# Messages kept by node instead of by representative edge, and the claims moved to the second node pass

## The diff under test

The message table gets a row for each node instead of one for each edge: messages are scatter-added at dst, so no winner is needed before the second edge stage. The table is zeroed group by group within the first node pass. The third edge stage gathers the messages by dst with POOL instead of reading them in plain order with SP. In the statistics each edge counts with a share, 1 / (number of edges with this dst), which comes as a third column of the per-node factors. Claims and winners are now issued by POOL in the second node pass, two per group: claims in the first 49 groups, winner reads in the last 49; the indices of the final rows are computed from them on VectorE ahead of the last stage.

```diff
-        msg_tab = dram("msg_tab", [EDGES + 2 * P, D])
+        msg_tab = dram("msg_tab", [N + 2 * P, D])
...
-        node_tab = dram("node_tab", [G * NG, 2])
+        node_tab = dram("node_tab", [G * NG, 3])
...
             def pace(n):
 
-                if n % 4 == 0 and n // 4 > 3:
-                    pool.wait_ge(p1["x1"].sem, 2 * (n // 4 - 3))
-
-            def claim_step(s):
+                if n % 2 == 0 and n // 2 > 3:
+                    pool.wait_ge(p1["x1"].sem, 2 * (n // 2 - 3))
+
+            def node_step(s):
                 t = s.k
-                if t == 0:
-                    pool.wait_ge(pre["prepared"].sem, 1)
-                    pool.wait_ge(pre["claim_cleared"].sem, 16)
-                    pool.wait_ge(p1["x1"].sem, 2)
-                pace(3 * t)
-                landed(pool, claim_out, s, 1)
-                pool.indirect_dma_start(claim_tab, rows_of(idx3[:, 0, t:t + 1]), edge_i[:, t:t + 1],
-                                        None).then_inc(claim_out[0].sem, 16)
-                if t == 0:
-                    pool.wait_ge(pre["dinv_out"].sem, 16)
                 for i in range(2):
-                    pace(3 * t + 1 + i)
-                    pool.indirect_dma_start(node_edge[:, t, i, :], None, node_tab, rows_of(idx3[:, i + 1, t:t + 1])
+                    pace(2 * t + i)
+                    pool.indirect_dma_start(node_edge[:, t, i, :], None, node_tab, rows_of(idx2[:, i, t:t + 1])
                                             ).then_inc(node_in[0].sem, 16)
...
-            def winner_step(s):
-                t = s.k
-                pace(3 * T + t)
-                pool.indirect_dma_start(winner_i[:, t:t + 1], None, claim_tab, rows_of(idx3[:, 1, t:t + 1])
-                                        ).then_inc(win_in[0].sem, 16)
...
             def e3_step(s):
                 if s.live():
-                    gather(e3_got, s, 1, x1_tab, e3_free)
+                    done(pool, e3["relu"], s, 4)
+                    landed(pool, ex_out, s, 4)
+                    gather(e3_got, s, 0, x1_tab, xg)
+                if s.k == 2:
+                    all_landed(pool, e2_out, S, dmas=2)
+                if s.live(2):
+                    done(pool, e3["m_turned"], s, 6)
+                    gather(msg_got, s, 0, msg_tab, msg_in, 2)
...
             def p2_step(s):
+                if s.live():
+                    for t in (2 * s.k, 2 * s.k + 1):
+                        if t < T:
+                            if t > 0:
+                                pool.wait_ge(claim_out[0].sem, 16 * t)
+                            pool.indirect_dma_start(claim_tab, rows_of(claim_idx[:, t:t + 1]), edge_i[:, t:t + 1],
+                                                    None).then_inc(claim_out[0].sem, 16)
+                        else:
+                            if t == T:
+                                pool.wait_ge(claim_out[0].sem, 16 * T)
+                            pool.indirect_dma_start(winner_i[:, t - T:t - T + 1], None, claim_tab,
+                                                    rows_of(idx2[:, 0, t - T:t - T + 1])).then_inc(win_in[0].sem, 16)
                 if s.live(1):
                     done(pool, p2["relu"], s, 1)
...
-            run_groups(pool, 1, p2_step)
+            run_written_out(G, 1, p2_step, XS)
...
-            pool.wait_ge(e3["lead"].sem, 1)
+            pool.wait_ge(f["ends"].sem, 5)
...
                     rows, n = group(x1_groups, s, 4)
                     sp.dma_start(rows, x1b[0:n, s.slot(4, 2), :]).then_inc(x1_out[s.slot(4, 2)].sem, 16)
+                    rows, n = group(msg_groups, s, 4)
+                    sp.dma_start(rows, zeros[0:n, :]).then_inc(pre["cleared"].sem, 16)
...
-                    done(sp, e3["m_turned"], s, 4)
-                    sp.dma_start(msg_in[:, s.slot(0, 4)].rearrange("p a d -> p (a d)"),
-                                 msg_rows[:, bass.ds(s.at() * (2 * D), 2 * D)]
-                                 ).then_inc(msg_got[s.slot(0, 4)].sem, 16)
...
-                if s.live():
-                    n = 2 * D
-                    sp.dma_start(m[:, bass.ds(s.at() * n, n)], zeros[:, 0:n]).then_inc(pre["cleared"].sem, 16)
...
+            dve.wait_ge(win_in[0].sem, 16 * T)
+            one = Chain(dve, f["ends"])
+            one(v.tensor_copy(winner[:], winner_i[:]))
+            one(v.tensor_tensor(final_f[:], winner[:], edge_no[:], ALU.is_equal))
+            one(v.tensor_tensor(winner[:], final_f[:], valid[:], ALU.mult))
+            one(v.scalar_tensor_tensor(out=final_f[:], in0=dst_f[:], scalar=-float(NOWHERE), in1=winner[:],
+                                       op0=ALU.add, op1=ALU.mult))
+            one.mark(v.tensor_scalar(final_idx[:], final_f[:], float(NOWHERE), None, ALU.add))
```

More of the change, by code:

```diff
@@ L29 @@
 ROW = D + 1
-EDGES = P * T
 EPS = 1e-5
@@ L72, in run, with run_written_out @@
         body(Step(s // unroll, s % unroll, s, n, unroll))
-def run_written_out(n, skew, body):
+def run_written_out(n, skew, body, unroll=4):
     for s in range(n + skew):
-        body(Step(s // 4, s % 4, s, n, 4))
+        body(Step(s // unroll, s % unroll, s, n, unroll))
 def run_groups(eng, skew, body):
@@ L177, in build @@
         iota_h = sb("iota_h", [P, G * J], F16)
-        trash_i = sb("trash_i", [P, 2, 2], I32)
-        trash = sb("trash", [P, 2, 2])
+        trash_i = sb("trash_i", [P, 2], I32)
+        trash = sb("trash", [P, 2])
         edge_i = sb("edge_i", [P, T], I32)
         edge_no = sb("edge_no", [P, T])
+        claim_idx = sb("claim_idx", [P, T], I32)
         winner_i = sb("winner_i", [P, T], I32)
@@ L186, in build @@
         node_ok = sb("node_ok", [P, G * J])
-        zeros = sb("zeros", [P, 2 * D])
+        zeros = sb("zeros", [P, J * D])
         w_sb = sb("w_sb", [P, 2, D])
@@ L203, in build @@
         g_b = sb("g_b", [P, 3, C])
-        idx3 = sb("idx3", [P, 3, T], I32)
+        idx2 = sb("idx2", [P, 2, T], I32)
         src_c = sb("src_c", [P, T])
@@ L211, in build @@
         src_delta = sb("src_delta", [P, T])
-        win_delta = sb("win_delta", [P, T])
+        dst_delta = sb("dst_delta", [P, T])
         int_a = sb("int_a", [P, T], I32)
@@ L216, in build @@
         last_in_pair = sb("last_in_pair", [P, T])
-        node_edge = sb("node_edge", [P, T, 2, 2])
+        node_edge = sb("node_edge", [P, T, 2, 3])
         final_idx = sb("final_idx", [P, T], I32)
@@ L221, in build @@
         deg = sb("deg", [P, G * J])
-        of_node = sb("of_node", [P, G * J, 2])
+        of_node = sb("of_node", [P, G * J, 3])
         dinv2 = sb("dinv2", [P, G * J])
@@ L266, in build @@
         osb = sb("osb", [P, 2, 2, 2 * D])
-        lead_f = sb("lead_f", [P, T])
-        lead = sb("lead", [P, T])
-        lead_now = sb("lead_now", [P, 4, 2])
+        final_f = sb("final_f", [P, T])
+        share = sb("share", [P, T])
+        share_now = sb("share_now", [P, 4, 2])
         g_sb = sb("g_sb", [P, 2, C + 1])
@@ L303, in build @@
         w_in, b_in = hb[:, 0, 0:2, :], hb[0:3, 0, 2, :]
-        x_groups, out_groups, x1_groups = groups(x), groups(out), groups(x1_tab)
+        x_groups, out_groups, x1_groups, msg_groups = (groups(t) for t in (x, out, x1_tab, msg_tab))
         def group(table, s, d=0):
@@ L318, in build @@
         edge_loads, loads, mlp_loads = [], [], []
[L320 to L324, removed]
+        for col, e in ((0, dst), (1, src)):
+            edge_loads += [(idx2[0:P - 16, col, :], e[0:(P - 16) * T].rearrange("(p t) -> p t", t=T)),
+                      (idx2[P - 16:P - 1, col, :], e[(P - 16) * T:(P - 1) * T].rearrange("(p t) -> p t", t=T)),
+                      (idx2[P - 1:P, col, 0:LASTP], e[(P - 1) * T:E].rearrange("(p t) -> p t", p=1)),
+                      (idx2[P - 1:P, col, LASTP:T], e[E - PAD:E].rearrange("(p t) -> p t", p=1))]
         for to, e, w in ((ea16_sb, ea16, R), (ea4_sb[:].rearrange("p t r -> p (t r)"), ea4, 4)):
@@ L342, in build @@
         EDGES_LOADED = 16 * len(edge_loads)
-        CLEARED = 16 * (S + 2)
-        pre = named("pre", "dve_chain consts edges mlp inputs prepared b3 claim_cleared cleared deg root dinv dinv_out")
+        CLEARED = 16 * (G + 2)
+        pre = named("pre", "dve_chain consts edges mlp inputs b3 claim_cleared claim_ready cleared deg root dinv dinv_out")
         cnt = named("cnt", "rbf onehot counted turned0 act0 layer1 act1 layer2 act2 layer3 act3 layer4 weights")
@@ L350, in build @@
                          "relu2 gram")
-        x_in, x1_out, claim_out, node_in, win_in = (sems("x_in", XS), sems("x1_out", 2), sems("claim_out", 1), sems("node_in", 1),
-                                                   sems("win_in", 1))
+        x_in, x1_out, node_in = sems("x_in", XS), sems("x1_out", 2), sems("node_in", 1)
+        claim_out, win_in = sems("claim_out", 1), sems("win_in", 1)
         e1 = named("e1", "own others chain_a chain_b chain_c eq sidx coef stats root norm relu turned ht xw v "
@@ L358, in build @@
```

(114 more changed lines are left out.)

## The computation

```python
h = relu(layernorm(x)); XW = h @ W + b
deg = 1 + count of edges by dst;  scaled = XW * rsqrt(deg)
x = x + (segment_sum(scaled[dst], src) + scaled) * rsqrt(deg)     # layer 0

h = relu(layernorm(x)); h0 = h[:, :64]; h1 = h[:, 64:] as (n, 64, 3)
tpw = MLP(edge_attr_16) as (E, 4, 64)
m0e, m1e = products of tpw, up(h)[src] and edge_attr_4            # a message of 256 values per edge
msg0, msg1 = segment_sum(m0e, dst), segment_sum(m1e, dst)
A0, A1 = msg0 @ W_lin0, msg1 @ W_lin1                             # then a polynomial B of A0, A1
o0, o1 = B0 @ WB0 + h0 @ Wsc0, B1 @ WB1 + h1 @ Wsc1
x = x + normalised over all nodes (o0, o1)                        # mean and variance over the n nodes
```

## Baseline

| | |
|---|---|
| median of 3 runs | 2300.1 us |
| profiled execution | 2300.0 us, span 2297.9 us |
| busy share of the span | PE 81%, DVE 79%, ACT 68%, POOL 52% |

### Profiler output for the unedited kernel

The page is one execution under the profiler, slowest core; times in us unless marked ns, Lnnn a source line. Parts: engine busy times, 40 slices in busy tenths (PEclk is TensorE's granted clock), DMA queues, the critical chain, the costliest instruction groups (busy, mean ns, idle before and its releaser), DMA issues.

```text
span 2297.9 us, 52945 instructions
## 1 busy us (share of the span) xinstructions
PE 1850.0 (81%) x13930; PEld 1459.2 (63%) x13930; DVE 1823.2 (79%) x8033; ACT 1554.4 (68%) x3485; POOL 1184.0 (52%) x1159
## 2 busy tenths in 40 slices
PE   6979999999999988888577787499997888888200
PEld 4657777777777765655466666387785777777200
DVE  6779999999999855445388888499996999999664
ACT  4768888888888744444366666388885888888200
POOL 2127666555555477777577777533330111112476
PEclk9989999999999999999799989799998999999655
DMA  5675444444444345555356666556663877877785
GB/s 172 238 194 172 157 156 166 151 163 166 157 156 166 126 73 78 80 82 80 62 109 121 117 121 120 121 176 199 192 192 122 279 276 278 280 277 279 244 268 173
DMA packets 195484, 387.11 MB, mean 168 GB/s; under 512 B 50096, under 2 KB 88781, under 8 KB 195366
## 3 DMA queue, kind: packets, MB, share of 16 engines
q1 hardware_dynamic: 122678, 310.43, 39.6%
q0 software_dynamic: 59584, 74.91, 17.9%
q10 hardware_dynamic: 13104, 0.61, 0.7%
HBM read 194.86 MB, written 193.49 MB: 169 GB/s over the span
## 4 chain that ended last, share of the span: by engine, by line
PE 41%; DVE 17%; issue 16%; POOL 12%; DMA 7%; ACT 5%; SPq 1%; DVEq 0%; POOLq 0%; ACTq 0%
PE bank L750 11%; POOL big L483 5%; PE bank L910 4%; PE bank L724 4%; POOL x_tab L494 4%; DVE st L1253 4%; PE bank L713 3%; PE bank L770 3%; DMA big<-x_tab,idx 3%; PE bank L855 2%; POOL msg_tab L494 2%; DMA out_dram<-hb,final_idx 2%; ACT hb L1001 2%; PE bank L879 2%; PE bank L880 2%
## 5 line engine op out<-in xcount | busy, mean ns | idle before, releaser
L1253 DVE BATCH_NORM_STATS2 st<-big 128x6 f32<-128x256 f32 x686 | 247.1, 415 | 210.2 <-DMA big<-in_x_dram,idx 125.6
L750 PE MATMUL bank<-w_sb,ht 128*128 128x256 f32 x1568 | 392.6, 393 | 0.0
L750 PEld LDWEIGHTS bank<-w_sb,ht 128*128 128x128 f32 x1568 | 282.8, 190 | 75.6 <-issue 44.8
L483 POOL DMA_INDIRECT big<-x_tab,idx x196 | 192.9, 984 | 182.7 <-ACT h L1001 126.1
L724 PE MATMUL bank<-ident,hb 128*128 128x128 f32 x1568 | 211.6, 278 | 57.9 <-ACT hb L1001 39.1
L955 ACT ACTIVATE sd<-mv,eps_col 128x4 f32<-128x4 f32 (+1 forms) x441 | 128.7, 292 | 188.9 <-DVE mv L1262 186.1
L538 POOL TENSOR_TENSOR big<-big,bias 128x256 f32<-128x256 f32 x98 | 71.7, 732 | 347.7 <-ACT hb L1001 347.7
L724 PEld LDWEIGHTS bank<-ident,hb 128*128 128x128 f32 x1568 | 175.9, 142 | 92.0 <-ACT hb L1001 39.5
L462 POOL DMA_INDIRECT node_edge<-node_tab,idx x196 | 188.2, 960 | 89.0 <-issue 52.3
L910 PE MATMUL bank<-fin_w,ht 128*128 128x128 f32 x1568 | 210.2, 288 | 24.7 <-ACT ht L1137 24.7
L967 ACT ACTIVATE h2b<-x1b,rs 128x256 f32<-128x256 f32 x392 | 214.4, 597 | 12.5 <-DVE rs L1316 1.4
(11 more groups left out here) (242 smaller groups left out, 4701.7 us busy)
## 6 DMA issues: line engine op xcount, KB each, us to landing
big<-in_x_dram SPq DMA_DIRECT2D x97, 512.0 KB, 4.5
x_tab<-x1b SPq DMA_DIRECT2D x97, 512.0 KB, 2.9
big<-x_tab SPq DMA_DIRECT2D x97, 512.0 KB, 3.6
out_dram<-x1b SPq DMA_DIRECT2D x97, 512.0 KB, 2.9
msg_tab<-zeros SPq DMA_DIRECT2D x50, 256.0 KB, 2.2
tpw_tab<-tpb SPq DMA_DIRECT2D x49, 256.0 KB, 2.0
tpb<-tpw_tab SPq DMA_DIRECT2D x49, 256.0 KB, 2.7
big<-msg_tab SPq DMA_DIRECT2D x49, 256.0 KB, 3.1
```

What stands on the lines that cost most here:

```text
L483: pool.indirect_dma_start(xg[:, s.slot(0, 4), i, :], None, table, rows_of(idx3[:, which, t:t + 1])).then_inc(got_sems[s.slot(0, 4)].sem, 16)
L750: last = mm(y, ht[:, q, (2 * j + k) * P:(2 * j + k + 1) * P], w_sb[:, k, :], start=False, stop=(j == 1 and k == 1))
L1253: last = v.bn_stats(st[:, k, j, :], row)
```

## A guess before measuring

TensorE was taken to bound the first node pass, POOL's chained claims the changed second. About 157 us for claims plus some 5 us for the third edge stage, less about 5 us, gave about 2457 us; predicted 2455 us, range 2390 to 2515.

## On the chip

The edit cost 6.7% of the run time.

The kernel takes 2452.46 us (median of 8 runs, 2448.94 to 2463.93) against 2299.66 us before (8 runs): ratio 1.0672, 95% interval 1.0655 to 1.0689. It is slower by about 153 us, and some 130 us of that lie in the second node pass.

The account below looks back on a forecast made before the run.

Parts of the forecast that it names:

- the claims set the pace of the second pass: Second node pass: two chained claims per group, 7.2 us against 3.97 us, delay the bias add; 49 times 3.2, about 157 us.
- 3.6 us from claim to claim: Second node pass: assumed time between chained claims, taken from first-pass waits; two make 7.2 us per group.
- The way out that was named: Second node pass: isolated claim lands within 1 us, two fit idle time; about 2298 us; faster 0.04, same 0.03.
- the winner reads fit into the pass: Second node pass, last 49 groups: two reads of about 1.25 us with the bias add, 3.3 us, under 3.97 us.
- the larger zeroing of the message table in the first pass lies off the path: First node pass: TensorE is busy 98 of 100 us at full clock, so larger zeroing lies off the path.
- The expected return of about 5 us: Ahead of the first edge stage and at the start: shorter chain and smaller zeroing return about 5 us.
- The two further gathers in the third edge stage: Third edge stage: gathers take 2.5 us of POOL's 3.1 us wait per step; some 5 us with the stage's start.

## Review

### Why the prediction was right, and where its terms were off

The main cause of the 153 us is a wait in POOL's stream in the second node pass. A claim is an indirect write that may start only when the one before it has landed. In the changed kernel a claim starts every 3.26 us, and each group of the pass has two of them ahead of its bias add, so a group takes 6.5 us where it took 3.79 us. VectorE cannot finish a group without that bias add: in the half of the pass that has the claims it waited for it 133.1 us, ScalarE waited 121.8 us for VectorE, and TensorE 102.5 us for ScalarE. The 49 groups with claims cost about 130 us; the pass grew from 367.9 to 497.1 us. With the same claims sent to four tables in turn, so that none waited for the last one, the pass took 367.2 us and the kernel 2320.91 us, with its final rows not written. With the claims back in the first node pass it took 366.9 us and the kernel, complete, 2319.33 us. With one chained claim per group, not two, the pass took 368.0 us, though the kernel was no better off (2431.84 us), as the winner reads then stood alone ahead of the last stage for 121.2 us. It is therefore not the issue of the transfers, nor their bytes, but the second landing within a group.

- That the claims set the pace of the second pass through POOL's order was right in mechanism and direction. The term was too large: the prediction put 3.6 us from claim to claim, read from the first pass, where two other transfers stand between claims. It measured 3.26 us. A group of the pass without claims was put at 3.97 us, from a single pair of bias adds; the mean over 98 groups is 3.79 us. Together 157 us were forecast and 129 us measured.
- The 3.6 us stood for one landing time, but the claims of the slowed pass have two: 52 of 98 landed within 2.6 us, most of them after 2.15 us, and the other 46 after 3.9 us on average, together 2.97 us. In the kernel with one claim per group only 6 landed within 2.6 us and the mean was 3.43 us, with the plain transfers at 268 GB/s, against 160 GB/s in the slowed pass. Of the 52, 50 met next to no plain transfers: a pass that waits for its claims leaves pauses in its own transfers, and the claims that fall into them land sooner.
- The way out that was named, a claim that lands within 1 us, did not come up: the quickest took 2.1 us.
- That the winner reads fit into the pass without slowing it was right: the half that has them takes 186.4 us for 49 groups, 3.8 us each.
- That the larger zeroing of the message table in the first pass lies off the path was wrong. It was argued from TensorE being busy 98 of 100 us at full clock; the pass instead grew by 14.5 us, from 641.6 to 656.1 us between the first and the last matmul of layer 0. With the zeroing moved out of it the matmuls took 646.2 us, and in three further kernels with the zeroing 652.1 to 654.5 us, so the zeroing accounts for 6 to 10 us. An engine that is busy for 98% of a stretch can still be slowed by added transfers.
- The expected return of about 5 us from the shorter chain ahead of the first edge stage and the smaller zeroing at the start did not show: from the last matmul of layer 0 to the first coefficients of the edge stage it is 11.7 us, 11.0 us before, and the first matmul of layer 0 starts at 146.1 us, 148.5 us before.
- The two further gathers in the third edge stage were put at 5 us with the start of that stage. From the last scatter-add of the second stage to the first output of the third it takes 5.4 us more than before, and 1.9 us more from there to the last output. So the size was about right; no run took the gathers away alone.

That the total of 2455 us is so close to 2452.46 us is luck in part, as errors cancelled: the claims were put 28 us too high, the first pass some 17 us too low, and the edge stages, with the pause behind the pass, made up most of what is left.

The Trainium skill (DMA: Bandwidth & Descriptors, Anatomy of one DMA — SWDGE (gpsimd) path) puts the fixed cost of a transfer issued by GpSimd at about 2.0 us, about constant and mostly the confirmation that the last bytes have landed. The trace agrees for the quicker half of the claims, which move 128 numbers each, hardly any bytes: 52 of 98 landed within 2.6 us, the quickest after 2.1 us. It does not agree for the others, which took 3.9 us on average and up to 6.3 us. Here the measurement decides: the cost is not constant.

### What to carry to other kernels

An engine's idle time can be filled with work, but not with a chain of waits unless the waits of one step together are shorter than the step: count the landings per step, not the busy time. The order within the engine's stream matters most; whatever stands behind the wait inherits it, and here one bias add of 0.73 us carried it to all engines. Where writes must follow one another, spread them to at most one landing per step, or put them into a stream on which nothing waits; in the first node pass the same 98 chained claims left the last matmul where it was without them, at 802.2 us.

### What was not expected of the hardware

The time to land of a small indirect write depends on what else the core transfers. Two claims of the changed kernel, from start to landing (window, busy us and instructions of each engine, granted clock, DMA share, GB/s):

```profile
1898.65:1900.80 2.15, 0.54 (x2) 0.54 (x3) 2.15 (x8) 1.66 (x4) 0.97 (x1) 0.62 0.01 0
1901.07:1904.48 3.41, 3.41 (x18) 3.41 (x18) 1.75 (x11) 1.91 (x5) 1.68 (x2) 0.50 0.79 275
```

The first met next to no other traffic and landed after 2.15 us, the second met 275 GB/s and took 3.41 us. It holds for nearly all 98: of the 52 that landed within 2.6 us, 50 met next to no plain transfers (a DMA share below 0.1 between 0.9 and 2.1 us after their start); the other 46 met a share of 0.78 or more.

And a pass with TensorE busy 98% at a granted clock of 1.00 still lost 6 to 10 us when plain writes of zeros raised its traffic from about 160 to about 235 GB/s and its DMA share from 0.46 to 0.66.
